# Cross-attention scores from float32r parts of query and keys instead of one fp32 product

### What does this kernel compute?

```python
Q = (x @ Wq.T).reshape(B, Sq, 16, 16).transpose(0, 2, 1, 3)      # B = 2, Sq = 1024
K = (ctx @ Wk.T).reshape(B, 64, 16, 16).transpose(0, 2, 1, 3)
scores = einsum('bhqd,bhkd->bhqk', Q, K) / sqrt(16)
scores = where(pad == 0, -10000.0, scores)
scores = where(causal, scores, -10000.0)
probs = softmax(scores)
out = einsum('bhqk,bhkd->bhqd', probs, V).transpose(0, 2, 1, 3).reshape(B, Sq, 256) @ Wo.T
```

### What was edited?

The query of a tile is kept as two float32r tiles: `cq_h`, which ScalarE copies as before but rounded, and `cq_l`, which VectorE makes as the PSUM value less `cq_h`. The keys are split in the same way once at the start (`kt_h`, `kt_l`, two VectorE instructions), and GpSimd spreads each into a block pattern (`kb_h`, `kb_l`). The scores are three float32r products where there was one in fp32. The wait for the query moves behind the mask matmul. Two semaphores are merged into one.

```diff
@@ -232,7 +232,8 @@
         x1w = sbe("x1w", [P, KD, YP], F32)
         kt = sbe("kt", [P, KD, P])
         v_sb = sbe("v_sb", [P, B, D])
-        kb = sbe("kb", [P, B * KD, HPT, SK])
+        kt_h, kt_l = sbe("kt_h", [P, KD, P], F32R), sbe("kt_l", [P, KD, P], F32R)
+        kb_h, kb_l = sbe("kb_h", [P, B * KD, HPT, SK], F32R), sbe("kb_l", [P, B * KD, HPT, SK], F32R)
         vb = sbe("vb", [P, B, PAIRS, 2 * VW])
         prob = sbe("prob", [P, 2, S])
         nmax = sbe("nmax", [P, 2])
...
@@ -272,7 +273,7 @@
         setup.close()
         x1T = sbe("x1T", [P, KD, B * S])
         cpT = sbe("cpT", [P, PAIRS, P])
-        cq = sbe("cq", [P, 2, KD, P])
+        cq_h, cq_l = sbe("cq_h", [P, 2, KD, P], F32R), sbe("cq_l", [P, 2, KD, P], F32R)
         octx = sbe("octx", [P, 2, D])
         oT = sbe("oT", [P, KD, P])
         x1q = sbe("x1q", [P, 2, KD, P])
...
@@ -620,8 +621,9 @@
                 for hc in range(KD):
                     for r in range(2):
                         rows = slice(r * HALF, (r + 1) * HALF)
-                        kv = kv_step(pool.tensor_tensor(kb[rows, b * KD + hc], kt[rows, hc, b * SK:(b + 1) * SK].unsqueeze(1).broadcast_to([HALF, HPT, SK]),
-                                                        blk[rows, r * HPT:(r + 1) * HPT].unsqueeze(2).broadcast_to([HALF, HPT, SK]), ALU.mult), kv)
+                        for kb, part in ((kb_h, kt_h), (kb_l, kt_l)):
+                            kv = kv_step(pool.tensor_tensor(kb[rows, b * KD + hc], f(part[rows, hc, b * SK:(b + 1) * SK]).unsqueeze(1).broadcast_to([HALF, HPT, SK]),
+                                                            blk[rows, r * HPT:(r + 1) * HPT].unsqueeze(2).broadcast_to([HALF, HPT, SK]), ALU.mult), kv)
                 for a in range(2):
                     rows = slice(a * SK, (a + 1) * SK)
                     kv = kv_step(pool.tensor_copy(vb[rows, b, :, a * VW:a * VW + DK],
...
@@ -931,7 +933,7 @@
                     turn_x1(NT - 1, (NT - 1) % 2, (NT - 1) // 2)
 
             def cquery_of(t, p, k):
-                pe.wait_ge(cqc, freed(t) + 1)
+                pe.wait_ge(cql, freed(t) + 1)
                 bank = query_bank(t)
                 for oc in range(KD):
                     for ic in range(KD):
...
@@ -953,11 +954,14 @@
                 for r in range(2):
                     rows = slice(r * HALF, (r + 1) * HALF)
                     pe.matmul(ps[:, r], ones_r[rows], hide_r[rows, p].rearrange("p h k -> p (h k)"), start=True, stop=False)
+                pe.wait_ge(cqc, done(t))
+                pe.wait_ge(cql, done(t))
                 for hc in range(KD):
-                    for r in range(2):
-                        rows = slice(r * HALF, (r + 1) * HALF)
-                        mm = pe.matmul(ps[:, r, hc * D:(hc + 1) * D], cq[rows, p, hc], kb[rows, p * KD + hc].rearrange("p h k -> p (h k)"),
-                                       start=False, stop=hc == KD - 1)
+                    for q, kb in ((cq_h, kb_h), (cq_h, kb_l), (cq_l, kb_h)):
+                        for r in range(2):
+                            rows = slice(r * HALF, (r + 1) * HALF)
+                            mm = pe.matmul(ps[:, r, hc * D:(hc + 1) * D], q[rows, p, hc], kb[rows, p * KD + hc].rearrange("p h k -> p (h k)"),
+                                           start=False, stop=hc == KD - 1 and q is cq_l)
                 mm.then_inc(cs_ps, 1)
 
             def cturn_p(t, p, k):
...
@@ -1036,7 +1040,7 @@
             def last_scores(t, p, k):
                 scores(t, p, k)
                 if isinstance(t, int) and t == NT - 1:
-                    pe.wait_ge(kv_ok, B * (2 * KD + 4))
+                    pe.wait_ge(kv_ok, B * (4 * KD + 4))
                     pe.wait_ge(mask_ok, 4 + B)
                     cquery_of(0, 0, 0)
 
...
@@ -1100,7 +1104,7 @@
 
             def turn_biases():
                 pe.wait_ge(f_b1, 16 * EARLY_STEPS)
-                pe.wait_ge(cqc, done(NT - 1))
+                pe.wait_ge(cql, done(NT - 1))
                 for j in range(KI):
                     mm = pe.transpose(ps[:, 4, j * EARLY_STEPS:(j + 1) * EARLY_STEPS], b1e[:, j * P:(j + 1) * P], ident[0:EARLY_STEPS, 0:EARLY_STEPS])
                 mm.then_inc(b1t, 1)
...
@@ -1315,7 +1319,7 @@
             def q_copy(t, p, k):
                 act.wait_ge(cq_ps, done(t))
                 act.wait_ge(cs_ps, freed(t))
-                act.activation(cq[:, p].rearrange("p k c -> p (k c)"), ps[:, query_bank(t), 0:D], ACT.Copy).then_inc(cqc, 1)
+                act.activation(cq_h[:, p].rearrange("p k c -> p (k c)"), ps[:, query_bank(t), 0:D], ACT.Copy).then_inc(cqc, 1)
 
             def p_out(t, p, k):
                 act.wait_ge(ctpa, done(t))
...
@@ -1626,6 +1630,10 @@
                     step(dve.tensor_copy(woT[:, :, P:P + E], ps[:, 5, D:D + KD * E].rearrange("p (k e) -> p k e", e=E)))
                     assert n[0] == KT_OK, n[0]
                 if t == 5:
+                    dve.wait_ge(c_dve, KT_OK)
+                    step(dve.tensor_copy(kt_h[:].rearrange(flat), kt[:].rearrange(flat)))
+                    dve.wait_ge(c_dve, KT_OK + 1)
+                    low(kt_l[:].rearrange(flat), kt[:].rearrange(flat), kt_h[:].rearrange(flat))
                     dve.wait_ge(c_mm, 5)
                     step(dve.tensor_copy(v_sb[:].rearrange("p b d -> p (b d)"), ps[:, 7]))
                     assert n[0] == SETUP_DVE, n[0]
...
@@ -1694,6 +1702,19 @@
                 dve.tensor_tensor(prob[:, p].rearrange(heads, k=SK), scored(t, p),
                                   hmax[:, p].unsqueeze(2).broadcast_to([P, HEADS, SK]), ALU.subtract).then_inc(csub, 1)
 
+            def cq_low(t, p, k):
+                if not (isinstance(t, int) and t < 2):
+                    cq_low_of(t, p, k)
+
+            def cq_low_of(t, p, k):
+                dve.wait_ge(cqc, done(t))
+                dve.tensor_tensor(cq_l[:, p].rearrange(flat), ps[:, query_bank(t), 0:D], f(cq_h[:, p].rearrange(flat)), ALU.subtract).then_inc(cql, 1)
+
+            def last_max(t, p, k):
+                row_max(t, p, k)
+                if isinstance(t, int) and t == NT - 1:
+                    cq_low_of(0, 0, 0)
+
             def last_finish(t, p, k):
                 if isinstance(t, int) and t == NT - 1:
                     head_max_of(0, 0, 0)
...
@@ -1703,8 +1724,10 @@
             def early_norm1(t, p, k):
                 if not (isinstance(t, int) and t == NT - 1):
                     norm1(t, p, k)
-
-            pipeline(dve, NT, [(3, last_finish), (2, p_low), (3, early_norm1), (1, row_max), (0, q_low)])
+                if isinstance(t, int) and t == NT - 2:
+                    cq_low_of(1, 1, 0)
+
+            pipeline(dve, NT, [(3, last_finish), (2, p_low), (3, early_norm1), (1, last_max), (0, q_low)])
 
             pv = ps[:, 5, 0:PAIRS * 2 * VW].rearrange("p (h c) -> p h c", c=VW)
 
...
@@ -1790,10 +1813,10 @@
             dve.wait_ge(low_ok, 2)
             order = [(3, head_inv), (4, logits_out), (3, head_norm), (4, largest), (4, norm2), (4, without_top), (4, chosen_mask),
                      (1, head_max), (1, sub_max), (4, rows_of), (3, stats2), (4, chosen_rows),
-                     (3, aggr2), (4, slots), (4, indices), (4, share_sum), (4, all_shares)]
+                     (3, aggr2), (4, slots), (4, indices), (4, share_sum), (4, all_shares), (0, cq_low)]
             ramp = [(3, head_inv), (4, logits_out), (3, head_norm), (1, first_scores), (4, largest), (4, norm2), (4, without_top), (4, chosen_mask),
                     (1, head_max), (1, sub_max), (4, rows_of), (3, stats2), (4, chosen_rows),
-                    (3, aggr2), (4, slots), (4, indices), (4, share_sum), (4, all_shares)]
+                    (3, aggr2), (4, slots), (4, indices), (4, share_sum), (4, all_shares), (0, cq_low)]
             m = [0]
             NB = CAP // SLOT
 
```

More of the change, by code:

```diff
@@ L46 @@
 PAD = 8 - K
-KEEP_OK, BV_OK, AL_OK, WVO_OK, VO_OK, TURNED_OK, KT_OK, SETUP_DVE = 2, 4, 5, 6, 8, 15, 17, 18
+KEEP_OK, BV_OK, AL_OK, WVO_OK, VO_OK, TURNED_OK, KT_OK, SETUP_DVE = 2, 4, 5, 6, 8, 15, 17, 20
 RAMP = 4
@@ L363, in decoder_layer @@
         t1 = count("t1"); x1c = count("x1c")
-        cq_ps = count("cq_ps"); cqc = count("cqc"); cs_ps = count("cs_ps"); first_ok = sem("first_ok"); causal_ok = sem("causal_ok")
+        cq_ps = count("cq_ps"); cqc = count("cqc"); cql = count("cql"); cs_ps = count("cs_ps"); first_ok = sem("first_ok"); causal_ok = sem("causal_ok")
         cmx = count("cmx"); csub = count("csub"); cex = count("cex"); ctp = count("ctp"); ctpa = count("ctpa"); cpca = count("cpca"); cpc = count("cpc"); co_ps = count("co_ps")
@@ L374, in decoder_layer @@
         lidx = count("lidx")
-        sc_early = sem("sc_early"); sc_late = sem("sc_late"); tb1 = sem("tb1"); f_b1 = sem("f_b1"); b1t = sem("b1t"); b1c = sem("b1c")
+        sc_early = sem("sc_early"); sc_late = sem("sc_late"); tb1 = sem("tb1"); f_b1 = sem("f_b1"); b1t = sem("b1t"); b1_gel = sem("b1_gel")
```

(13 more changed lines are left out.)

### What does the profiler show before the change?

The page is one execution under the profiler, slowest core; times in us unless marked ns, Lnnn a source line. Parts: engine busy times, 40 slices in busy tenths (PEclk is TensorE's granted clock), DMA queues, the critical chain, the costliest instruction groups (busy, mean ns, idle before and its releaser), DMA issues.

```text
span 560.6 us, 14238 instructions
## 1 busy us (share of the span) xinstructions
PE 536.6 (96%) x4048; PEld 499.6 (89%) x4048; DVE 394.5 (70%) x866; ACT 322.1 (57%) x658; POOL 281.9 (50%) x287
## 2 busy tenths in 40 slices
PE   6999999999998999999999999999999999999784
PEld 5988988898887999988888999999999999999762
DVE  2645655555666877788453788878888897898755
ACT  2424334333335655555564878787777888788505
POOL 6650111011112676776667266677777667665713
PEclk9999999999999999999999999999999999999978
DMA  8599999992000232324979999999999999998395
GB/s 264 191 383 384 386 386 385 386 376 97 1 1 1 75 124 86 132 85 155 315 235 263 267 259 267 263 254 260 270 262 254 266 268 263 252 253 223 40 272 195
DMA packets 91558, 127.49 MB, mean 227 GB/s; under 512 B 6708, under 2 KB 62708, under 8 KB 91528
## 3 DMA queue, kind: packets, MB, share of 16 engines
q1 hardware_dynamic: 76328, 107.23, 57.7%
q0 software_dynamic: 14304, 19.67, 17.6%
q10 hardware_dynamic: 896, 0.23, 0.2%
HBM read 62.59 MB, written 64.52 MB: 227 GB/s over the span
## 4 chain that ended last, share of the span: by engine, by line
PE 89%; DMA 3%; DVE 2%; issue 2%; ACT 2%; POOL 0%; DVEq 0%; ACTq 0%; SPq 0%; POOLq 0%
PE ps L395 18%; PE ps L396 18%; PE ps L397 18%; PE ps L975 4%; PE ps L902 3%; PE ps L1164 3%; PE ps L1083 3%; PE ps L938 3%; PE ps L1097 3%; PE ps L959 2%; PE ps L967 2%; PE ps L1220 2%; PE ps L1019 1%; PE ps L1023 1%; PE ps L1026 1%
## 5 line engine op out<-in xcount | busy, mean ns | idle before, releaser
L709 POOL DMA_INDIRECT expert_sum<-yb,home_row x76 | 154.7, 2035 | 81.5 <-DVE home_row L1930 61.5
L395 PE MATMUL ps<-gT_h,w_h 128*128 128x256 f32 x288 | 83.6, 290 | 1.3 <-issue 1.3
L395 PE MATMUL ps<-w_h,h_h 128*128 128x256 f32 x288 | 81.0, 281 | 0.7 <-DVE h_l L1916 0.7
L396 PE MATMUL ps<-w_l,h_h 128*128 128x256 f32 x288 | 81.5, 283 | 0.0
L397 PE MATMUL ps<-w_h,h_l 128*128 128x256 f32 x288 | 81.4, 283 | 0.0
L397 PE MATMUL ps<-gT_h,w_l 128*128 128x256 f32 x288 | 80.6, 280 | 0.0
L396 PE MATMUL ps<-gT_l,w_h 128*128 128x256 f32 x288 | 80.5, 280 | 0.0
L655 POOL DMA_INDIRECT expert_rows<-x_all,idx x64 | 63.9, 999 | 26.5 <-issue 19.1
L1916 DVE TENSOR_TENSOR h_l<-hf,h_h 128x1024 fp32r<-128x1024 f32 x35 | 42.9, 1226 | 28.8 <-ACT h_h L1494 28.7
L635 POOL TENSOR_SCALAR ve<-mv 128x1 f32<-128x1 f32 x16 | 3.5, 220 | 111.3 <-DVE mv L1653 111.3
L1487 ACT ACTIVATE hf<-ps,b1s 128x256 f32<-128x256 f32 x140 | 55.1, 485 | 7.2 <-PE ps L397 7.0
(11 more groups left out here) (300 smaller groups left out, 1408.4 us busy)
## 6 DMA issues: line engine op xcount, KB each, us to landing
expert_rows<-zeros SPq DMA_DIRECT2D x32, 1152.0 KB, 14.4
w1f<-in_L_ffn_w SPq DMA_DIRECT2D x40, 512.0 KB, 4.8
w2f<-in_L_ffn_w SPq DMA_DIRECT2D x40, 512.0 KB, 6.0
xg<-expert_rows SPq DMA_DIRECT2D x40, 288.0 KB, 4.0
expert_sum<-zeros SPq DMA_DIRECT2D x10, 256.0 KB, 9.9
x_all<-in_x SPq DMA_DIRECT2D x8, 256.0 KB, 8.0
expert_sum<-x_all SPq DMA_DIRECT2D x8, 256.0 KB
total<-expert_sum SPq DMA_DIRECT2D x4, 512.0 KB, 6.6
```

Source lines behind the costliest of these rows:

```text
L395: pe.matmul(o, ah, bh, start=first, stop=False)
L396: pe.matmul(o, ah, bl, start=False, stop=False)
L709: pool.indirect_dma_start(out=sums[p], out_offset=bass.IndirectOffsetOnAxis(ap=home_row1[:, t, c:c + 1] if early else home_row[:, p, c:c + ...
```

### How long did it take before?

| | |
|---|---|
| median of 3 runs | 564.36 us (564.08 to 565.95) |
| the profiled execution | 562.39 us, span 560.6 us |
| TensorE (PE) busy | 536.6 us, 96% |
| its weight loads (PEld) busy | 499.6 us, 89% |
| VectorE (DVE) busy | 394.5 us, 70% |
| ScalarE (ACT) busy | 322.1 us, 57% |
| GpSimd (POOL) busy | 281.9 us, 50% |
| chain that ended last | PE 89%, of which L959 (the cross scores) 3% |

### What happened to the run time?

Change in run time: +0.46%.

The kernel got slower: 567.07 us, the median of 36 runs (563.71 to 572.02), against 564.46 us (562.3 to 566.95, 36 runs) before. The ratio is 1.0046, 95% interval 1.0032 to 1.006, which is 2.6 us. The prediction was 562.4 us, 560.5 to 566.0.

A forecast was written before the change was run, and what follows sets the result against it. The prediction took TensorE to be the limit in the cross-attention tiles: 564.4 - 2.2 (score products) + 0.4 (busy VectorE) = 562.6 us, set at 562.4 as pairs may come closer; range 560.5 to 566.0, faster 0.50, same 0.33, slower 0.17.

The forecast's parts named there:

- the float32r pairs run side by side: Cross-attention score product: two float32r matmuls on different row halves run in parallel; six pairs take 0.72 us instead of 0.86.
- 0.1 us to spare in a plain tile: Cross tiles: VectorE's low part is ready near 205.4, TensorE wants it at 205.54; the added subtraction takes 0.4 us.
- The danger that the forecast named: Score product: weight loads or float32r streams do not overlap, 1.44 us instead of 0.86 on 16 tiles; 573 us, partly overlapping 568.
- the loss at the table tiles, set at 0.4 us: Between 240 and 255 us, VectorE busy 14.04 of 15 us: a tile or two lose some tenths, 0.4 us added.
- The 1.16 us of idle time: VectorE's idle time in a cross tile near 205 us, in which the 0.4 us subtraction was to fit.
- the gain of 0.14 us in each of 16 tiles, 2.2 us: Cross-attention scores: 0.72 us instead of 0.86 a tile, 2.2 us over 16 tiles, nearly all on TensorE's path.
- the causal tiles: The first tiles of the cross stage: should neither gain nor lose much.

### Why was the prediction wrong?

**The main cause.** The kernel got 2.6 us slower because in three cross-attention tiles VectorE has extra steps to do, which set up the table of the first expert steps, and now makes the query's low part ahead of them, for which it first waits for ScalarE's copy of the query. Before, VectorE ran these table steps in that gap. In the first two of the tiles it now idles 0.76 us in front of them and works 0.42 us more, and TensorE, which needs VectorE's normalised attention output `octx` next, stands still. The tile distance is the time from TensorE's transposition of `octx` in one tile to that in the next: the three with the table grew from 21.07 to 23.87 us together, 2.80 us. Experiments show it from four sides. The wait alone, put into the kernel before with no work, cost 1.70 us in these distances and made the kernel slower by a factor of 1.0028 (95% interval 1.0006 to 1.005). The low part with the fp32 product kept made it slower by a factor of 1.0059 (1.004 to 1.0079). With the wait gone for these three tiles and the work kept, the distances were 21.73 us and the ratio 1.0003 (0.9979 to 1.0026). With the table steps merely put first they were 21.76 us; the ratio there, 1.0016 (0.9985 to 1.0047), is too wide to tell that kernel from the changed one, so for it the distances carry the argument. In these distances the wait alone costs 1.70 us, the work alone 0.66 us, both together 2.80 us; where the remaining 0.44 us comes from is open.

**Right: the float32r pairs run side by side.** The forecast read from the mask product that two float32r matmuls on different halves of the rows run at the same time, and counted six pairs at 0.12 us, 0.72 us, against 0.86 for the fp32 product. The pairs do start 0.12 us apart, and the product adds 0.75 us to the chain, or 0.70 us where the low part is not waited for. The forecast gave the low part 0.1 us to spare in a plain tile; that margin was not there, TensorE waits 0.05 us for it. The danger that the forecast named, streams one behind the other (which by its own terms gives about 574 us, not 573), did not occur. The Trainium skill (TensorE: Matmul & The Clock Gate, Part 3: Packing small matmuls — row/col tiling) says that matmuls with fewer than 128 rows, placed on different tiles of the array, can run concurrently in it. The trace agrees: the two matmuls of a pair span 0.30 to 0.33 us together where one alone lasts 0.28, and the next pair starts 0.12 us after them.

**Wrong: the loss at the table tiles, set at 0.4 us, was 2.8 us.** This is the term that turned the sign, and it failed because the wait was not in it. I read that VectorE was busy 14.04 of 15 us there and took off some tenths for a fuller engine. That part was about right: with the work kept and only the wait taken out in these tiles, 0.66 us was lost. The other 2.1 us came back with the wait. The 1.16 us of idle time that the low part was to use was read from a plain tile; in these three tiles the table steps lay in it, on the path. And the new instruction brought a wait with it that could not end before TensorE's query projection and ScalarE's copy, whatever VectorE had to do behind it. The diff showed the order of the functions, and the timeline of before showed the table steps starting right behind the last routing step; both were enough to see it. The Trainium skill (same page, Architectural detail: the array is 16× 32×32, not 1× 128×128) states that ScalarE's and VectorE's queues are strictly first in, first out. By that rule, nothing behind the wait can pass it; the trace agrees with 0.76 us of idle time in front of table steps that before ran right behind the last routing step.

**Wrong: the gain of 0.14 us in each of 16 tiles, 2.2 us.** Only 0.4 us of it is seen between the eight plain tiles (54.21 to 53.83 us). Three of them are 0.12 us closer. The other five, four of which run in the hardware loop, came 0.06 us closer at most: TensorE got ahead, and the next wait took over. There the matmuls that work out the places of the routed rows (`positions`), some way behind the scores, add 0.07 to 0.20 us to the chain where they added 0.01 to 0.05 before. The timeline has these start 0.14 or 0.15 us after the end of ScalarE's last copy of the turned output, in each of the four loop tiles. They did so in the kernel before as well, but there TensorE came to them hardly earlier than the copy let it: the copy ended 0.91 to 0.97 us after the start of TensorE's transposition in these tiles, and ends 0.98 to 1.12 us after it now. It is the same with only the products changed and no low part: these tiles are 6.79, 6.72, 6.79 and 6.72 us apart there, not 6.64 as the tiles ahead of the loop. That TensorE is busy all the time, and alone on the chain, does not say how much of a saving will stay: the next wait was only about 0.1 us behind. That ScalarE's copy is that wait was read from the timelines, not tested.

**Wrong, small: the causal tiles.** I had said that they would neither gain nor lose. The first tile distance is 7.81 us instead of 7.51 in every kernel with the low part, and 7.51 or 7.50 in the two experiments without. VectorE's `octx` starts 0.27 us later there (177.81 instead of 177.54). It does not wait for the low part, which was done by 176.67; in the chain of waits the time stands as issue, in which the engine waits for nothing that the profile shows (0.41 us in front of `octx`, 0.09 before), and why is open.

**The sum.** -0.2 us in self-attention (as much as two profiles of unchanged code differ there), +0.3 in the causal tile, -0.4 in the plain tiles, +2.8 at the table and +0.3 in the last two tile distances make +2.8 us between the two profiles, two stretches left out that are taken up next; +2.6 us was measured between the medians.

**Not the cause: the lower clock.** In the profile of the changed kernel TensorE had its lower clock level (1.2 GHz, granted clock 0.50) between 180 and 185 us and took 1.9 us more for that tile. That was a good suspect, as the profile of the kernel before had 1.00 there. But the clock fell at the same place in the kernel with only a wait added, in the one with only the products changed, which was the fastest, and in those with the loss undone. It did not fall in the kernel with the low part alone, which had the whole loss at the table tiles. Whether the change makes the fall more frequent stays open: there is one profile of each kernel. The mean granted clock of a run was below 0.99 in 16 of 29 runs of the kernel before (those made with the experiments) and in 25 of 38 of the changed one, and those runs were 0.9 and 1.5 us longer in the median (565.55 against 564.7, and 567.36 against 565.91). But that mean does not single out this fall: it is 0.991 in the profile of the kernel before, without the fall, and 0.992 in that of the kernel with the wait alone, with it.

**Open.** The products alone gained 2.8 to 5.4 us by the interval, of which the tile distances explain 1.0. After the last transposition of `octx` the profile of the changed kernel is 3.9 us longer than that of the kernel before (288.4 against 284.5 us), with a 7.34 us transfer of expert sums on its chain near the end, where the kernel before has one of 5.15 us. The profiles of the experiments lie between 284.4 and 286.4, and the kernel with the low part alone, with the whole loss at the table tiles, is at 284.4; so I don't count this against the change, but why it varies was not tried.

### What carries over to other kernels?

Where an engine works its instructions in order, a new instruction costs its work and also its wait: everything behind it in the queue starts no earlier than its last input. So place it by the time at which its input arrives, and check that place in every kind of iteration, not only in the most frequent one; here exchanging two entries of the order took back 2.1 of the 2.8 us that three tiles had lost. And before a saving on the bottleneck is multiplied by the number of tiles, look how close the next wait is: of 0.12 us a tile, five of eight tiles kept half at most.

### What did the runs show of the hardware?

Two float32r matmuls on 64 rows each and 256 columns, on different halves, cost about 0.12 us together, as much as one on 128 rows; twelve of them took 0.70 us where four fp32 matmuls, also in pairs, took 0.86 us. So three float32r products replace one in fp32 at a small gain even where the halves already ran side by side.

The granted clock fell to its lower level (1.2 GHz) for some microseconds behind the causal tiles, where TensorE waits for VectorE and GpSimd, in the profiles of five of seven kernels, and one cannot tell from that stretch in which: TensorE was busy 3.42 of the 5 us from 175 to 180 us in the kernel before and the clock stayed, and 3.41 us in the kernel with only a wait added and the clock fell. The tile distance there was 1.6 to 1.9 us longer each time than in the kernel before. One profile can't show that a change caused it.
